# The first batch of an attention stage reordered, and the high parts of later keys moved from ScalarE to VectorE

**Profiler page.** The page is one execution under the profiler, slowest core; times in us unless marked ns, Lnnn a source line. Parts: engine busy times, 40 slices in busy tenths (PEclk is TensorE's granted clock), DMA queues, the critical chain, the costliest instruction groups (busy, mean ns, idle before and its releaser), DMA issues. The chain is left out here.

```text
span 899.1 us, 14020 instructions
## 1 busy us (share of the span) xinstructions
PE 842.5 (94%) x4816; PEld 696.0 (77%) x4816; DVE 671.9 (75%) x1379; ACT 448.3 (50%) x1110; POOL 384.4 (43%) x275
## 2 busy tenths in 40 slices
PE   4799999997999999999988999999999899999987
PEld 4477777765788888888876888888888778787865
DVE  5766767765755446644479988888899999999876
ACT  3899999994433326333454233333353434344314
POOL 1445455453120000000326666655575666776544
PEclk9999999999999999999999999999999999999999
DMA  8000000000333233333213332222233333131102
GB/s 296 25 25 1 26 1 0 1 1 1 94 105 98 79 103 121 112 119 105 94 70 118 108 120 81 115 95 88 97 117 118 118 117 117 71 118 51 55 1 94
DMA packets 19875, 73.64 MB, mean 82 GB/s; under 512 B 3824, under 2 KB 3824, under 8 KB 15856
## 3 DMA queue, kind: packets, MB, share of 16 engines
q1 hardware_dynamic: 19824, 72.99, 23.5%
HBM read 70.88 MB, written 2.10 MB: 81 GB/s over the span
## 5 line engine op out<-in xcount | busy, mean ns | idle before, releaser
L437 POOL TENSOR_TENSOR a_p<-a_p,a_rinv 128x1024 f32<-128x1024 f32 x64 | 94.7, 1501 | 108.3 <-DVE a_rinv L603 108.3
L177 POOL TENSOR_TENSOR a_wq0l<-a_q_raw,a_wq0h 128x768 fp32r<-128x768 f32 x32 | 63.2, 1988 | 145.2 <-ACT a_wq0h L149 145.2
L476 ACT ACTIVATE a_p<-a_sc,a_nmax 128x256 f32<-128x256 f32 (+1 forms) x256 | 112.9, 453 | 2.6 <-DVE a_nmax L578 2.6
L177 POOL TENSOR_TENSOR a_wq1l<-a_q_raw,a_wq1h 128x768 fp32r<-128x768 f32 x32 | 63.0, 1982 | 58.2 <-ACT a_wq1h L149 58.2
L1058 DVE SCALAR_TENSOR_TENSOR f_gated<-f_th,banks 128x512 f32<-128x512 f32 x28 | 19.2, 687 | 91.2 <-ACT f_th L968 91.2
L578 DVE CUSTOM_DVE_ANT_0 a_sc<-a_ps_s,a_bias 128x256 f32<-128x256 f32 (+1 forms) x256 | 74.4, 346 | 7.5 <-PE a_ps_s L722 7.2
L968 ACT ACTIVATE f_th<-banks 128x512 f32<-128x512 f32 x28 | 16.7, 598 | 111.2 <-PE banks L283 111.2
L1530 DVE TENSOR_TENSOR early<-banks,early 128x1536 f32<-128x1536 f32 (+2 forms) x48 | 58.5, 1219 | 15.1 <-PE banks L283 13.4
L924 POOL TENSOR_TENSOR f_ln_rstd<-f_ln_ve,mhalf 128x2 f32<-128x2 f32 x4 | 2.8, 697 | 142.9 <-DVE f_ln_ve L215 142.9
L1537 DVE TENSOR_REDUCE a_sc<-early 128x12 f32<-128x1536 f32 (+2 forms) x48 | 58.1, 1211 | 0.6
L758 PE MATMUL a_ps_t<-ident,a_p 128*128 128x128 f32 x384 | 55.2, 281 | 2.8 <-ACT a_pt_k L501 2.7
(11 more groups left out here) (317 smaller groups left out, 2769.8 us busy)
## 6 DMA issues: line engine op xcount, KB each, us to landing
a_q_raw<-wqkv SPq DMA_DIRECT2D x15, 1536.0 KB, 6.3
a_p_raw<-wproj SPq DMA_DIRECT2D x16, 1024.0 KB, 4.8
gu_raw<-ffn SPq DMA_DIRECT2D x28, 512.0 KB, 4.1
early<-ffn SPq DMA_DIRECT2D x28, 256.0 KB, 2.7
a_xs<-hidden SPq DMA_DIRECT2D x4, 512.0 KB, 3.5
x<-hidden SPq DMA_DIRECT2D x1, 2048.0 KB, 13.8
out<-x SPq DMA_DIRECT2D x8, 256.0 KB, 2.0
a_q_raw<-wqkv SPq DMA_DIRECT2D x4, 384.0 KB, 3.3
```

The lines of the kernel that those rows point to most:

```text
L177: self.nc.gpsimd.tensor_tensor(self.wq2[e][1][:, kc, :], self.q_raw[:, kc, :], self.wq2[e][0][:, kc, :].bitcast(F32), ALU.subtract).then_i ...
L437: nc.gpsimd.tensor_tensor(p[:, c % 2, :, :], p[:, c % 2, :, :], spread(rinv[:, c % 2, t, :], 2, p.shape[-1]), ALU.mult).then_inc(done, 1)
L476: last = nc.scalar.activation(p[:, c % 2, j, :], s[:, c % 2, j, :], ACT.Exp, scale=-1.0, bias=nmax[:, c % 2, j:j + 1], accum_out=rsum[:, c ...
```

**Old kernel.**

| what | time |
|---|---|
| median of three runs | 901.48 us |
| the profiled execution, its own time | 900.85 us |
| its span | 899.1 us |
| granted TensorE clock, mean over the span | 0.99 of full |
| busy in the span: PE, DVE, ACT, POOL | 842.5, 671.9, 448.3, 384.4 us |
| stretch 72.4 to 120.0 us (within the attention's batches), 47.6 us: PE, DVE, ACT, POOL busy | 45.70, 34.15, 44.47, 24.04 us |
| spacing of the first projections' matmuls, before 17.1 us and after | 0.21 and 0.12 us |

**Computes.**

```python
def _L0_attn_ref(hidden_states, Wq, Wkv, Wo):
    b, s, h = hidden_states.shape
    scale = HEAD_DIM ** (-0.5)
    q = (hidden_states @ Wq).reshape(b, s, NUM_HEADS, HEAD_DIM)
    kv = hidden_states @ Wkv
    k, v = (kv[..., :HEAD_DIM], kv[..., HEAD_DIM:])
    scores = jnp.einsum('bqhd,bkd->bhqk', q, k) * scale
    pos = jnp.arange(s)
    slopes = jnp.asarray(_alibi_slopes(NUM_HEADS))
    bias = slopes[:, None, None] * (pos[None, None, :] - pos[None, :, None]).astype(jnp.float32)
    causal = pos[None, :] <= pos[:, None]
    scores = jnp.where(causal[None, None], scores + bias[None], -jnp.inf)
    attn = jax.nn.softmax(scores, axis=-1)
    out = jnp.einsum('bhqk,bkd->bqhd', attn, v).reshape(b, s, h)
    return out @ Wo
...
x = _layernorm(x + _L0_attn_ref(x, L0_attn_Wq, L0_attn_Wkv, L0_attn_Wo), axis=-1)
x = _layernorm(x + _L0_ffn_ref(x, L0_ffn_ln_w, L0_ffn_gate_w, L0_ffn_up_w, L0_ffn_down_w), axis=-1)
x = _layernorm(x + _L1_attn_ref(x, L1_attn_weight_qkv, L1_attn_weight_proj), axis=-1)
x = _layernorm(x + _L1_ffn_ref(x, L1_ffn_w_latent, L1_ffn_dec_w, L1_ffn_dec_b, L1_ffn_bias), axis=-1)
```

**Change tried.** The first batch: the first tokens are loaded in two halves. ScalarE copies the tokens ahead of the query weights, and the output weights in four pieces between the keys and the queries of batch 0 instead of at once in step 1. VectorE makes only the 4 biases of step 0; GpSimd makes the other 28 (a new semaphore `bias_sb`) and, in place of VectorE, the low part of the output weights. TensorE makes the second half of the first queries after the first scores. The later batches: the four scaled key copies go from ScalarE to VectorE, in front of their low parts.

```diff
@@ -337,7 +337,7 @@
         x_in, xs_in, wkv_in, wo_in = sem("x_in"), sem("xs_in"), sem("wkv_in"), sem("wo_in")
         wq_in = [sem(f"wq_in{i}") for i in range(2)]
         const = sem("const")
-        w_hi, w_lo = sem("w_hi"), sem("w_lo")
+        w_hi, w_lo, wo_lo, bias_sb, xs2_in = sem("w_hi"), sem("w_lo"), sem("wo_lo"), sem("bias_sb"), sem("xs2_in")
         xt_ps, xt_hi, xt_lo = sem("xt_ps"), sem("xt_hi"), sem("xt_lo")
         q_ps, q_hi, q_lo = sem("q_ps"), sem("q_hi"), sem("q_lo")
         k_ps, kb_hi, kb_lo, v_ps, v_sb = sem("k_ps"), sem("kb_hi"), sem("kb_lo"), sem("v_ps"), sem("v_sb")
@@ -354,7 +354,7 @@
         x_view = hidden.rearrange("s (h p) d -> p (s h) d", p=P)
         xs_view = hidden.rearrange("s (h p) d -> s p h d", p=P)
         CONSTS = 11
-        NW = 5
+        NW = 4
         STEPS, TAIL = range(NC0), range(NC0, NC0 + 3)
 
 
@@ -383,8 +383,9 @@
 
         @block.sync
         def _(sp):
-            sp.dma_start(xs[:], xs_view[0]).then_inc(xs_in, 16)
+            sp.dma_start(xs[:, :, 0:D // 2], xs_view[0][:, :, 0:D // 2]).then_inc(xs_in, 16)
             sp.dma_start(wkv_raw[:], wkv.rearrange("(c p) n -> p c n", p=P)).then_inc(wkv_in, 16)
+            sp.dma_start(xs[:, :, D // 2:D], xs_view[0][:, :, D // 2:D]).then_inc(xs2_in, 16)
             for i in range(2):
                 sp.dma_start(wq_raw[:, 2 * i:2 * i + 2, :],
                              wq.rearrange("(c p) n -> p c n", p=P)[:, 2 * i:2 * i + 2, :]).then_inc(wq_in[i], 16)
@@ -424,6 +425,13 @@
                                              fill=MASKED, base=P, pattern=[[-1, B]], channel_multiplier=1))
             assert own.k == CONSTS
             nc.gpsimd.memset(sh.dec, 0.0).then_inc(dec_zero, 1)
+            for slot in range(QH, H0):
+                slope = alibi_slopes(H0)[chunk_head(slot // QH, slot % QH)]
+                nc.gpsimd.tensor_scalar_mul(bias[:, slot, :], distance[:], slope).then_inc(bias_sb, 1)
+            for kc in range(KC):
+                pool.wait_ge(w_hi, NW + kc + 1)
+                nc.gpsimd.tensor_tensor(wo2[1][:, kc, :], wo_raw[:, kc, :], wo2[0][:, kc, :].bitcast(F32),
+                                        ALU.subtract).then_inc(wo_lo, 1)
 
             def power(b):
                 pool.wait_ge(var_sb, b + 1)
@@ -451,9 +459,11 @@
             act.wait_ge(wkv_in, 16)
             nc.scalar.activation(wk2[0][:], spread(wkv_raw[:, :, 0:DH0], 2, P // DH0), ACT.Copy).then_inc(w_hi, 1)
             nc.scalar.activation(wv2[0][:], spread(wkv_raw[:, :, DH0:], 2, P // DH0), ACT.Copy).then_inc(w_hi, 1)
-            for i in range(2):
-                act.wait_ge(wq_in[i], 16)
-                nc.scalar.activation(wq2[0][:, 2 * i:2 * i + 2, :], wq_raw[:, 2 * i:2 * i + 2, :], ACT.Copy).then_inc(w_hi, 1)
+
+            def wo_high(kcs):
+                act.wait_ge(wo_in, 16)
+                for kc in kcs:
+                    nc.scalar.activation(wo2[0][:, kc, :], wo_raw[:, kc, :], ACT.Copy).then_inc(w_hi, 1)
 
             def q_high(b, k):
                 act.wait_ge(q_ps, 2 * b + k + 1)
@@ -489,9 +499,6 @@
                     lagging = c < NC0 + 2 and (before or c >= 2)
                     if more and c == NC0 - 1:
                         q_high(b + 1, 0)
-                    if not before and c == 1:
-                        act.wait_ge(wo_in, 16)
-                        nc.scalar.activation(wo2[0][:], wo_raw[:], ACT.Copy).then_inc(w_hi, 1)
                     if (before or c >= 4) and c % 2 == 0:
                         act.wait_ge(pv_ps, KC * b + c // 2 - 1)
                         nc.scalar.activation(ot2[0][:, (c // 2 - 2) % KC, :], ps_o[:, 0:B], ACT.Copy).then_inc(ot_hi, 1)
@@ -502,8 +509,6 @@
                                                  ACT.Copy).then_inc(pt_act, 1)
                     if more and c == 5:
                         x_high(b + 1)
-                    if more and c == NC0 - 1:
-                        k_high(b + 1)
                     if c < NC0:
                         exponentials(g, c, 1, p1, sc1, nmax1, max1, exp1, before or c >= 2)
                     if lagging and c % 2 == 0:
@@ -512,14 +517,20 @@
                                              ps_t[:, c % 2, :].rearrange("p (j n) -> p j n", j=QH), ACT.Copy).then_inc(pt_act, 1)
                     if c < NC0:
                         exponentials(g, c, 0, p0, sc0, nmax0, max0, exp0, before or c >= 2)
+                    if not before and c == 0:
+                        q_high(0, 1)
                     if more and c == NC0 - 1:
                         q_high(b + 1, 1)
 
             x_high(0)
+            for i in range(2):
+                act.wait_ge(wq_in[i], 16)
+                nc.scalar.activation(wq2[0][:, 2 * i:2 * i + 2, :], wq_raw[:, 2 * i:2 * i + 2, :], ACT.Copy).then_inc(w_hi, 1)
             act.wait_ge(const, CONSTS)
             k_high(0)
-            for k in range(2):
-                q_high(0, k)
+            wo_high((0, 1))
+            q_high(0, 0)
+            wo_high((2, 3))
             work(0, STEPS, False, True)
             with act.Fori(1, S - 1) as b:
                 work(b, STEPS, True, True)
@@ -550,6 +561,10 @@
                                             pick(rows).bitcast(F32), ALU.subtract).then_inc(q_lo, 1)
 
             def k_low(b):
+                if b > 0:
+                    dve.wait_ge(k_ps, b + 1)
+                    for j in range(QH):
+                        nc.vector.tensor_scalar_mul(kb2[0][:, j, :], k_bank(b), own_rows[:, j:j + 1]).then_inc(kb_hi, 1)
                 dve.wait_ge(kb_hi, QH * (b + 1))
                 for j in range(QH):
                     nc.vector.scalar_tensor_tensor(out=kb2[1][:, j, :], in0=k_bank(b), scalar=own_rows[:, j:j + 1],
@@ -568,6 +583,7 @@
                 return sh.x[:, bass.ds(2 * b + t, 1), :].rearrange("p a d -> p (a d)")
 
             def residual(b):
+                dve.wait_ge(x_in, 16)
                 for t in range(2):
                     dve.wait_ge(wo_ps, 2 * b + t + 1)
                     out = tile(b, t) if isinstance(b, int) and b == S - 1 else res[:, t, :]
@@ -589,6 +605,8 @@
                         q_low(b + 1, 0)
                     if c < NC0:
                         dve.wait_ge(s1_ps, g + 1)
+                        if not before and c >= 1:
+                            dve.wait_ge(bias_sb, QH * c)
                         if before or c >= 2:
                             dve.wait_ge(exp0, g - 1)
                         for j in range(QH):
@@ -620,8 +638,6 @@
                         nc.vector.tensor_copy(vt[:], ps_y[:, 1, 0:B]).then_inc(vt_sb, 1)
                     if c == 2:
                         v_copies(b)
-                    if not before and c == 2:
-                        low(4, wo2[1][:], wo_raw[:], wo2[0][:])
                     if more and c == 5:
                         x_low(b + 1)
                     if before and c == 6:
@@ -637,25 +653,19 @@
                         for t in range(NT // 2):
                             nc.vector.tensor_scalar_mul(sh.xr[:, t, :], sh.x[:, t, :], rms["rstd"][:, t:t + 1])
 
-            def biases(slots):
-                for slot in slots:
-                    slope = alibi_slopes(H0)[chunk_head(slot // QH, slot % QH)]
-                    own.step(nc.vector.tensor_scalar_mul(bias[:, slot, :], distance[:], slope))
-
             own.step(nc.vector.memset(v[:], 0.0))
             dve.wait_ge(const, CONSTS)
-            biases(range(H0 // 4))
-            x_low(0)
+            for slot in range(QH):
+                slope = alibi_slopes(H0)[chunk_head(0, slot)]
+                own.step(nc.vector.tensor_scalar_mul(bias[:, slot, :], distance[:], slope))
             low(0, wk2[1][:], spread(wkv_raw[:, :, 0:DH0], 2, P // DH0), wk2[0][:])
             low(1, wv2[1][:], spread(wkv_raw[:, :, DH0:], 2, P // DH0), wv2[0][:])
+            x_low(0)
             for i in range(2):
                 low(2 + i, *(x[:, 2 * i:2 * i + 2, :] for x in (wq2[1], wq_raw, wq2[0])))
-            biases(range(H0 // 4, H0 // 2))
             k_low(0)
-            biases(range(H0 // 2, H0))
             q_low(0, 0)
             own.settle()
-            dve.wait_ge(x_in, 16)
             work(0, STEPS, False, True)
             for b in range(1, S - 1):
                 work(b, STEPS, True, True)
@@ -668,12 +678,13 @@
 
             def x_transposed(b):
                 pe.wait_ge(xs_in, 16 * b + 16)
-
                 if isinstance(b, int) and b == 1:
                     pe.wait_ge(v_sb, 2)
                 elif not isinstance(b, int):
                     pe.wait_ge(res_sb, 2 * b - 2)
                 for k in range(2):
+                    if isinstance(b, int) and b == 0 and k == 1:
+                        pe.wait_ge(xs2_in, 16)
                     for c in range(2):
                         for t in range(2):
                             at = 256 * c + 128 * t
@@ -694,6 +705,8 @@
                 if not (isinstance(b, int) and b == 0):
```

(11 more changed lines are left out.)

**Effect.** The kernel now needs 1.4% more time.

The changed kernel took 913.27 us (median of four runs, 911.02 to 916.13) against 901.43 us: 1.0137 times the time before, 95% interval 1.0112 to 1.0161, 12 us slower. The profiled execution had a span of 911.0 us against 899.1.

What follows compares the result with a forecast made beforehand. The prediction took the path to the first scores and, at batch boundaries, VectorE's key parts with TensorE and ScalarE waiting behind them as the bounds. 6.3 - 0.5 - 2.7 = 3.1 us saved gave 898.3 us, range 893.5 to 901.8.

Steps and rivals of the forecast that it cites:

- The start: Before the first scores of batch 0: first masked scores at about 19.4 us instead of 25.73, 6.3 us saved.
- the way to a slower time: GpSimd's biases and weights delay the first normalization 3 us, each boundary costs 1.5 us: 904.4 us; chance of slower 0.05.
- The loss within batch 0: Query copies of 1.2 us enter ScalarE's stream and VectorE waits for them before the next chunk: 0.5 us lost.
- The boundaries: At three batch boundaries VectorE's high parts delay its low parts; ScalarE's saved time turns idle: 0.9 us longer each, 2.7 in all.

**Why the prediction was wrong.**

The forecast was a kernel 3.1 us faster; it is 12 us slower.

The main cause: GpSimd was given 28 biases of 128 x 256 and took 26.7 us for them, 0.95 us each, where VectorE takes 0.21. Together with the low part of the output weights, 4.9 us, they held it until 36.5 us, while the reciprocals of step 0 (what GpSimd multiplies the exponentials by) were there at 27. The first normalization started over 9 us late, TensorE waited 7.1 us for it and ScalarE 10.0 us for TensorE's transposes. With nothing but the biases given back to VectorE the first attention stage was 7.7 us ahead of the changed kernel at its seventh step, and the kernel took 905.1 us instead of 913.3 (0.3% and 1.4% more than the kernel before, each against its own runs).

Point by point:

- The start: with fewer biases in front of them, the first masked scores were forecast at 19.4 us instead of 25.7, and measured at 19.36. The path was right; that the number was hit to 0.1 us is in part luck. The first queries were to take 0.21 us a matmul at first and end near 16; they took 0.12 throughout and ended at 15.0. Behind TensorE's wait of 2.1 us that followed, the granted clock was 0.52 between 17.0 and 19.8 us, and VectorE waited 2.29 us for the first scores instead of 1.4. In the second trace of the changed kernel the wait of TensorE was the same and the clock stayed at 1.00, VectorE's wait was 1.40 and the scores started at 17.82.
- The step that failed: in the sum, GpSimd's new work had the term zero. It appeared only as the way to a slower time, with 3 us of delay, and it was never worked out what 28 biases cost there. The nearest rows before were a cast and a mask of the same shape on GpSimd, 0.40 us each; by these the biases end at about 16 us and, with 1.3 us for each of four pieces, which GpSimd took for another subtraction of 128 x 512 in the kernel before, the weights at about 21: before the reciprocals, and so without a delay. GpSimd took more than twice 0.40 us for each multiplication, and the term came out at 8.3 us (9.2 in a second trace). So the step that failed is an instruction moved to GpSimd without a price; the nearest rows would not have given the price, only a row of this operation. The Trainium skill ("GPSIMD Engine Reference", "Engine selection") calls VectorE the place for elementwise work, and one-input operations on GpSimd roughly line-rate; here the one-input multiplication took 4.5 times VectorE's time, and the measurement decides.
- The loss within batch 0 was given as 0.5 us, for VectorE's wait for the second half of the query copies, which now come behind the first scores. This wait was 2.43 us, because ScalarE makes the copies behind eight exponentials, and it is the whole fall from 6.37 us ahead at the first scores to 3.97 at the first reciprocal. It stayed: with biases and keys both given back the kernel ran 3.8 us ahead through the stage, not 5.8.
- The boundaries were understood: the high parts on VectorE stand in front of the low parts, and ScalarE's saved 3.3 us turn into a wait (2.85 us, for TensorE's outputs). The size was forecast as 0.9 us each, 2.7 in all (VectorE free at 66.96 us, copies of 1.36 and low parts of 1.66, against an end at 69.23 before: that gives 0.75). Measured were 1.0 to 1.3 each and 3.4 in all in one trace; three others with the keys on VectorE had one boundary of 2.7 to 2.8 us, with TensorE's granted clock at 0.79 over 8 us of it, and 4.9 to 5.0 in all. Four copies took 1.65 us instead of 1.36. Put into the kernel before alone, the keys on VectorE made it 1.0044 times as long.
- The way to a slower time was added up wrong: 6.3 saved, 3 for a late normalization and 4.5 at the boundaries make 902.7 us, not 904.4. Its 3 us for the normalization measured about 8.
- The first trace of the changed kernel, taken apart at these places: 6.4 us gained, 2.4 given back in step 0, 8.3 lost to GpSimd (with the clock that fell behind TensorE's wait), 3.4 at the boundaries, 7.7 us lost in all.
- The rest of the 12 us comes in later stages whose code is the same, and is only partly settled. The first traces show 4.1 us lost there, second traces of the same two kernels 2.5 us won; each holds stretches in which TensorE's granted clock was at 1.2 instead of 2.4 GHz behind a pause, in part at other places from trace to trace. In one such pause of the kernel before, at 860 us, the clock fell in one execution and not in another, and the last stretch came out 3.8 us longer. The Trainium skill ("TensorE: Matmul & The Clock Gate", Part 1, "What's actually happening") says of the start of a kernel that the same kernel makes 6, 11 or 14 matmuls at the low clock, from run to run; in these traces the falls within the kernel, too, differ from one execution to the next. By the medians the changed kernel is 10 to 12 us slower (ratios 1.0115 and 1.0137). Its stage accounts for 7.8 us of that in the first pair of traces and 9.8 in the second; the remaining 0 to 4 us stay open.

The new order of the first batch is in itself a gain: with the later biases on VectorE and the keys on ScalarE the kernel took 0.9974 (0.9955 to 0.9992) of the time before.

**What to carry to other kernels.**

Before work goes to an engine that looks idle, price each instruction on that engine by a row of the same operation there, or by a small run if there is none, add them up, and compare the end with the first moment at which that engine's own work is due: 26 us of idle time were there, and the new work took 32. An engine that is the limit of the steps may still gain nothing at a boundary; follow the chain through the engine that takes the work over, as its two halves then run one after the other. A slow first step shows in every later one, so a table of the same landmarks in two traces finds the place of a loss.

**What the runs showed of the hardware.**

- GpSimd took 0.85 us (median of 28) for a multiplication of 128 x 256 float32 by a constant, one every 0.95 us on average; for a cast of the same shape 0.40 us. The two slowest, 1.37 and 1.26 us from 9.9 and 11.3 us on, lay beside VectorE's subtraction for the query weights. VectorE made eight such multiplications in 1.71 us.
- VectorE's multiplications were held up beside a busy GpSimd. In the kernel with biases and keys both given back, twelve took 4.48 us from 27.98 us on, while GpSimd normalized from 27.35 to 30.29. The loss is in the first two, of 1.41 and 1.13 us; the ten behind 30.3 us came every 0.20 us, as the eight before with GpSimd idle. The view of the biases' tile from 27.9 to 30.3 us (how many, then the shortest, median and longest in ns), and the timeline of GpSimd:

```profile
L658 DVE TENSOR_SCALAR a_bias<-a_distance x2: 1127/1267/1407, 28.0 to 29.3; 128x256 f32<-128x256 f32 x2
...
27.35 2.94 POOL L442 TENSOR_TENSOR a_p<-a_p,a_rinv 128x1024 f32<-128x1024 f32 x2 [8.27 <-DVE a_rinv L616]
```

- TensorE's wait of 7.1 us for GpSimd was followed by work at the half clock: the granted clock was 0.51 from 38.4 to 44.6 us (1.2 GHz), and 1.00 behind it. Eight transposes took 1.97 us right behind the wait and 1.09 at the first boundary, at 2.4 GHz, so the late engine is paid for a second time. The boundary's transposes:

```profile
66.70 1.09 PE L771 MATMUL a_ps_t<-ident,a_p 128*128 128x128 f32 x8
```
